# The last 128 examples through the perceptron: layer 1 plane by plane, layer 2 row by row, relus shared

### What is the reference?

```python
e = jnp.stack([tbl_0[ids[:, 0]], ..., tbl_31[ids[:, 31]]], axis=1)   # (2048, 32, 128)
dot = jnp.einsum('bnd,bmd->bnm', e, e)
iu, ju = jnp.triu_indices(32, k=1)
z = dot[:, iu, ju]                                                   # (2048, 496)
h = jnp.concatenate([z, dense_ctx], axis=1)                          # (2048, 512)
h = jnp.maximum(h @ W_top1 + b_top1, 0.0)                            # (2048, 512)
h = jnp.maximum(h @ W_top2 + b_top2, 0.0)                            # (2048, 256)
y = h @ W_top3                                                       # (2048, 1)
```

### Which lines change?

Only the last block's perceptron is touched.

- First half: same matmuls in the same banks, but VectorE does all six relus (as add and max in one instruction) instead of ACT. ACT goes from its stores straight to the wait for the stores and to its eight loads.
- Second half, layer 1: the loads of each plane have a semaphore of their own. TensorE waits for plane r and runs it against the four column groups, which accumulate in four PSUM banks that the look-ups and transposes no longer use. Layer 3 of the first half stands between plane 0 and plane 1.
- Second half, layer 2: row r (a relued column group of layer 1) goes against both output groups as soon as its relu is done, into the two banks of `dots`.
- Second half, relus: ACT does groups 0 and 2 of layer 1 and group 0 of layer 2, VectorE the others. The number of matmuls, loads and relus is unchanged.

```diff
--- before.py
+++ after.py
@@ -151,6 +151,10 @@
         hidden = [pb(f"hidden{n}", [P, H1]) for n in range(2)]
         looked = [pb(f"looked{n}", [P, 2, BS]) for n in range(BANKS)]
         y_ps = hidden[0][:, BS:BS + BLOCK_TILES]
+
+        last_y_ps = hidden[1][:, BS:BS + 1]
+        last1 = [looked[0][:, 0, 0:P], looked[1][:, 0, 0:P], looked[2][:, 0, 0:P], trans[:, 0, :]]
+        last2 = [dots[:, at:at + P // FEATS, :].rearrange("p t m -> p (t m)") for at in (0, QT // 2)]
 
         ids_loaded = sem("ids_loaded")
         lookup_ids_loaded = sem("lookup_ids_loaded")
@@ -179,7 +183,12 @@
         moved_act = sem("moved_act")
         moved_dve = sem("moved_dve")
         dots_stored = sem("dots_stored")
-        pairs_loaded = [sem(f"pairs_loaded{h}") for h in range(2)]
+        pairs_loaded = sem("pairs_loaded")
+        last_loaded = [sem(f"last_loaded{r}") for r in range(PLANES)]
+        last1_out = sem("last1_out")
+        last2_out = sem("last2_out")
+        relu_dve = sem("relu_dve")
+        relu_last = sem("relu_last")
         layer_out = sem("layer_out")
         relu_done = sem("relu_done")
         y_out = sem("y_out")
@@ -204,7 +213,7 @@
                 src = bass.AP(tensor=spread.tensor, offset=half_no(k, h0) * QUADS * QUAD + (d + 1) * QT,
                               ap=[[ROW + QT, FEATS], [QUAD, halves * QUADS], [1, QT]])
                 queue.dma_start(pairs[rows:rows + 32, d // 4, h0 * P:(h0 + halves) * P].rearrange(
-                    "p (q t) -> p q t", t=QT), src).then_inc(loaded, DMA)
+                    "p (q t) -> p q t", t=QT), src).then_inc(loaded[d // 4], DMA)
 
         block = ctx.enter_context(nc.Block())
 
@@ -238,16 +247,16 @@
                     if k > 1:
 
                         sp.wait_ge(layer_out, (C1 + C2) * (k - 2) + C1)
-                    load_slabs(sp, k - 1, 0, 2, range(0, SLABS, 2), pairs_loaded[0])
+                    load_slabs(sp, k - 1, 0, 2, range(0, SLABS, 2), PLANES * [pairs_loaded])
                 if k < LAST:
                     load_rows(k + 1)
                 store_dots(sp, k, 0, range(QUADS))
             sp.wait_ge(dots_stored, (half_no(LAST, 0) + 1) * QUADS * DMA)
             sp.wait_ge(layer_out, (C1 + C2) * (LAST - 1) + C1)
-            load_slabs(sp, LAST, 0, 1, range(SLABS), pairs_loaded[0])
+            load_slabs(sp, LAST, 0, 1, range(SLABS), PLANES * [pairs_loaded])
             store_dots(sp, LAST, 1, (0, 1))
             sp.wait_ge(dots_stored, BLOCKS * BLOCK_TILES * QUADS * DMA)
-            load_slabs(sp, LAST, 1, 1, range(0, SLABS, 2), pairs_loaded[1])
+            load_slabs(sp, LAST, 1, 1, range(0, SLABS, 2), last_loaded)
 
             sp.wait_ge(y_moved, BLOCKS + 2)
             sp.dma_start(out.rearrange("(p t) o -> p (t o)", t=TILES), y_sb[:]).then_inc(stored, DMA)
@@ -338,6 +347,9 @@
             def move_results(n, y, dst):
                 dve.wait_ge(y_out, n + 1)
                 nc.vector.tensor_copy(dst, y).then_inc(y_moved, 1)
+
+            def relu(ps, dst, bias, done=relu_dve):
+                nc.vector.tensor_scalar(dst, ps, bias, 0.0, ALU.add, ALU.max).then_inc(done, 1)
 
             dve.sem_inc(y_moved)
             dve.wait_ge(first_rows_loaded, DMA)
@@ -382,8 +394,19 @@
                     make_onehots(k + 1, 2, slice(1, None))
                     make_onehots(k + 1, EARLY, slice(0, 1))
                 move_dots(k, 1)
-            for h in range(2):
-                move_results(LAST + h, y_ps[:, h:h + 1], y_sb[:, 2 * LAST + h:2 * LAST + h + 1])
+            for c in range(C1):
+                dve.wait_ge(layer_out, (C1 + C2) * LAST + (c + 1))
+                relu(hidden[c % 2][:, HALVES[0]], h1T[:, c, HALVES[0]], b1_sb[:, c:c + 1], relu_done)
+            for c in range(C2):
+                dve.wait_ge(layer_out, (C1 + C2) * LAST + (C1 + c + 1))
+                relu(hidden[c][:, HALVES[0]], h2T[:, c, HALVES[0]], b2_sb[:, c:c + 1])
+            move_results(LAST, y_ps[:, 0:1], y_sb[:, 2 * LAST:2 * LAST + 1])
+            for c in range(1, C1, 2):
+                dve.wait_ge(last1_out, c + 1)
+                relu(last1[c], h1T[:, c, HALVES[1]], b1_sb[:, c:c + 1])
+            dve.wait_ge(last2_out, 2)
+            relu(last2[1], h2T[:, 1, HALVES[1]], b2_sb[:, 1:2])
+            move_results(LAST + 1, last_y_ps, y_sb[:, 2 * LAST + 1:2 * LAST + 2])
 
         @block.scalar
         def _(act):
@@ -473,7 +496,7 @@
                         if k > 1:
 
                             act.wait_ge(layer_out, (C1 + C2) * (k - 2) + C1)
-                        load_slabs(act, k - 1, 0, 2, range(1, SLABS, 2), pairs_loaded[0])
+                        load_slabs(act, k - 1, 0, 2, range(1, SLABS, 2), PLANES * [pairs_loaded])
                 relu(k - 1, 0)
                 move_turned(k, 0, GROUPS - 1)
                 relu(k - 1, 1)
@@ -500,14 +523,14 @@
             move_turned(LAST, 1, 4)
             move_dots(LAST, 1)
             store_dots(act, LAST, 1, (2, 3))
-            for u in range(C1):
-                relu(LAST, u, HALVES[0])
             act.wait_ge(dots_stored, BLOCKS * BLOCK_TILES * QUADS * DMA)
-            load_slabs(act, LAST, 1, 1, range(1, SLABS, 2), pairs_loaded[1])
-            for u in range(C1, C1 + C2):
-                relu(LAST, u, HALVES[0])
-            for u in range(C1 + C2):
-                relu(LAST + 1, u, HALVES[1])
+            load_slabs(act, LAST, 1, 1, range(1, SLABS, 2), last_loaded)
+            for c in range(0, C1, 2):
+                act.wait_ge(last1_out, c + 1)
+                nc.scalar.activation(h1T[:, c, HALVES[1]], last1[c], ACT.Relu, bias=b1_sb[:, c:c + 1]
+                                     ).then_inc(relu_last, 1)
+            act.wait_ge(last2_out, 1)
+            nc.scalar.activation(h2T[:, 0, HALVES[1]], last2[0], ACT.Relu, bias=b2_sb[:, 0:1]).then_inc(relu_last, 1)
 
         @block.tensor
         def _(pe):
@@ -613,7 +636,7 @@
                 for i in range(EARLY, LOOKUPS):
                     turn(k, 0, i - EARLY + 1)
                     look_up(k, i)
-                pe.wait_ge(pairs_loaded[0], SLABS * DMA * k)
+                pe.wait_ge(pairs_loaded, SLABS * DMA * k)
 
                 pe.wait_ge(y_moved, k)
                 layer1(k - 1, 0)
@@ -658,20 +681,39 @@
             turn(LAST, 1, 4)
             for part in range(PARTS):
                 dot(LAST, 1, part)
-            pe.wait_ge(pairs_loaded[0], SLABS * DMA * BLOCKS)
+            pe.wait_ge(pairs_loaded, SLABS * DMA * BLOCKS)
             pe.wait_ge(y_moved, BLOCKS)
             for c in range(C1):
                 layer1(LAST, c, HALVES[0])
             for c in range(C2):
                 layer2(LAST, c, HALVES[0])
-            layer3(LAST, (0,))
-            pe.wait_ge(pairs_loaded[1], SLABS * DMA)
-            pe.wait_ge(y_moved, BLOCKS + 1)
-            for c in range(C1):
-                layer1(LAST + 1, c, HALVES[1])
+
+            for r in range(PLANES):
+                pe.wait_ge(last_loaded[r], 4 * DMA)
+                for c in range(C1):
+                    inst = nc.tensor.matmul(last1[c], w1_sb[:, r, c * P:(c + 1) * P], pairs[:, r, HALVES[1]],
+                                            start=(r == 0), stop=(r == PLANES - 1))
+                    if r == PLANES - 1:
+                        inst.then_inc(last1_out, 1)
+                if r == 0:
+                    pe.wait_ge(relu_dve, C2)
+                    for c in range(C2):
+                        inst = nc.tensor.matmul(y_ps[:, 0:1], h2T[:, c, HALVES[0]], w3_sb[:, c:c + 1],
+                                                start=(c == 0), stop=(c == C2 - 1))
+                    inst.then_inc(y_out, 1)
+            for r in range(C1):
+                pe.wait_ge(relu_dve if r % 2 else relu_last, C2 + r // 2 + 1 if r % 2 else r // 2 + 1)
+                for c in range(C2):
+                    inst = nc.tensor.matmul(last2[c], w2_sb[:, r, c * P:(c + 1) * P], h1T[:, r, HALVES[1]],
+                                            start=(r == 0), stop=(r == C1 - 1))
+                    if r == C1 - 1:
+                        inst.then_inc(last2_out, 1)
+            pe.wait_ge(relu_last, C1 // 2 + 1)
+            pe.wait_ge(relu_dve, C2 + C1 // 2 + 1)
             for c in range(C2):
-                layer2(LAST + 1, c, HALVES[1])
-            layer3(LAST + 1, (1,))
+                inst = nc.tensor.matmul(last_y_ps, h2T[:, c, HALVES[1]], w3_sb[:, c:c + 1],
+                                        start=(c == 0), stop=(c == C2 - 1))
+            inst.then_inc(y_out, 1)
 
 
 def slab_rows():
```

### What does the profiler show before the change?

How to read it: one execution, slowest core, us unless ns; L and a number is a source line. 1 busy time by engine, 2 the same in 40 slices (tenths; PEclk the granted TensorE clock), 3 DMA queues, 4 the chain that set the end, 5 groups by cost and what they waited for, 6 DMA issues and landing times.

```text
span 456.1 us, 14884 instructions
## 1 busy us (share of the span) xinstructions
PE 394.8 (87%) x6544; PEld 360.5 (79%) x6544; DVE 187.9 (41%) x479; ACT 124.9 (27%) x259; POOL 325.5 (71%) x324
## 2 busy tenths in 40 slices
PE   0387799999799989999799979999899988999566
PEld 0387688988799879888699869998799877987455
DVE  3699473743064432753064431553145432520000
ACT  2244322222122331323222321232222322223212
POOL 4788777777777777777777777777777777777300
PEclk9999999999899999999999998999999999999799
DMA  7888631733136131633136131452327231342330
GB/s 197 217 220 222 243 108 50 145 119 98 53 101 167 46 98 52 143 116 98 52 94 170 47 98 52 111 148 57 93 60 173 80 98 52 103 89 65 90 73 6
DMA packets 53415, 49.05 MB, mean 108 GB/s; under 512 B 42796, under 2 KB 43116, under 8 KB 53256
## 3 DMA queue, kind: packets, MB, share of 16 engines
q1 hardware_dynamic: 25720, 24.48, 19.7%
q0 software_dynamic: 10240, 20.99, 17.5%
q10 hardware_dynamic: 17424, 3.17, 3.9%
HBM read 40.15 MB, written 8.58 MB: 107 GB/s over the span
## 4 chain that ended last, share of the span: by engine, by line
POOL 55%; issue 18%; PE 12%; DMA 7%; DVE 4%; ACT 1%; ACTq 1%; POOLq 0%; SPq 0%
POOL gathered L269 55%; PE looked L526 5%; DMA place<-tbl 4%; PE dots L555 3%; DVE low L305 2%; DVE onehot L327 1%; PE trans L539 1%; PE hidden L565 1%; DMA first_rows_sb<-first_rows 1%; DMA gathered<-tbl,rows_all 1%; ACT high L395 1%; DMA counts_sb<-row_counts 1%; ACTq L206 1%; DMA pairs<-spread 1%; PE hidden L572 0%
## 5 line engine op out<-in xcount | busy, mean ns | idle before, releaser
L269 POOL DMA_INDIRECT gathered<-tbl,rows_all x320 | 325.3, 1016 | 101.8 <-issue 96.0
L526 PE MATMUL looked<-onehot,high 125*128 125x256 f32 x816 | 208.1, 294 | 24.4 <-DVE onehot L327 24.1
L526 PE MATMUL looked<-onehot,low 125*128 125x256 f32 x816 | 201.6, 286 | 0.0
L526 PEld LDWEIGHTS looked<-onehot,high 125*128 125x128 f32 x816 | 158.7, 194 | 27.2 <-DMA eye_sb<-eye 18.7
L526 PEld LDWEIGHTS looked<-onehot,low 125*128 125x128 f32 x816 | 159.0, 195 | 0.0
L327 DVE TENSOR_SCALAR onehot<-row_sb 125x512 fp32r<-125x512 f16 (+1 forms) x416 | 149.4, 429 | 15.6 <-PE looked L526 15.4
L539 PE MATMUL trans<-eye_sb,gathered 128*128 128x128 f32 x320 | 51.4, 284 | 26.0 <-DMA gathered<-tbl,rows_all 20.1
L403 ACT COPY embT<-trans 128x512 f32<-128x512 f32 x80 | 47.1, 589 | 88.8 <-PE trans L539 62.0
L411 ACT COPY embT<-looked 128x256 f32<-128x256 f32 x96 | 33.3, 398 | 129.3 <-PE looked L526 124.3
L539 PEld LDWEIGHTS trans<-eye_sb,gathered 128*128 128x128 f32 x320 | 36.2, 144 | 34.6 <-issue 25.1
L565 PE MATMUL hidden<-pairs,place 128*128 128x256 f32 (+1 forms) x288 | 61.6, 360 | 1.7 <-DMA pairs<-spread 1.5
(11 more groups left out here) (15 smaller groups left out, 39.1 us busy)
## 6 DMA issues: line engine op xcount, KB each, us to landing
spread<-dots_sb SPq DMA_DIRECT2D x62, 128.0 KB
row_sb<-lookup_rows SPq DMA_DIRECT2D x7, 768.0 KB
gathered<-tbl,rows_all POOLq DMA_INDIRECT x320
place<-tbl SPq DMA_DIRECT2D x9, 448.0 KB
pairs<-spread SPq DMA_DIRECT2D x56, 32.0 KB
pairs<-spread ACTq DMA_DIRECT2D x56, 32.0 KB
place<-tbl SPq DMA_DIRECT2D x3, 560.0 KB
place<-w SPq DMA_DIRECT2D x1, 1024.0 KB
```

What stands on the lines that cost most here:

```text
L269: nc.gpsimd.indirect_dma_start(out=gathered[:, n % SLOTS, j, :], out_offset=None, in_=tables[f], in_offset=bass.IndirectOffsetOnAxis(ap=ro ...
L526: inst = nc.tensor.matmul(looked[i % BANKS][:, j - 2 * i, :], part[0:RP, cols], onehot[0:RP, place, j - 2 * i, :], start=(c == 0 and j == ...
```

### How fast was the old version?

| what | before |
|---|---|
| time, median of 3 runs | 458.08 us (456.76 to 462.0) |
| the profiled execution's own time | 457.94 us |
| its span | 456.1 us |
| busy: PE, PEld, POOL, DVE, ACT | 394.8, 360.5, 325.5, 187.9, 124.9 us |
| granted TensorE clock, mean | 0.984 |
| chain that ended last, whole span | POOL 55%, issue 18%, PE 12%, DMA 7%, DVE 4% |
| 436.60 to 441.30 us: PE busy, clock | 4.10 us, 1.00 |
| 441.30 to 446.67 us: PE busy, clock | 2.66 us, 1.00 |
| 446.67 to 454.30 us: PE busy, clock | 6.50 us, 1.00 |
| last dots moved to SBUF | 435.86 to 436.55 us |
| last gather issued | 426.58 us |

### What happened to the run time?

New time over old: 0.9923, so faster.

The changed kernel took 455.13 us (median of 19 runs, 453.3 to 458.83) where the kernel before took 458.54 us beside it (19 runs, 456.14 to 464.84): ratio 0.9923, 95% interval 0.9895 to 0.995. That is 3.4 us less, and the interval allows 2.3 to 4.8. The profiled execution has a span of 453.8 us, against 456.1 before. Every ratio in this document is to the kernel before as it ran in the same session, over the fast runs alone, and times of different sessions are compared by it: the kernel before had a median of 461.49 us beside the first four experiments and 461.31 beside the last two.

What follows compares the result with a forecast made beforehand. Only the tail, one chain from loads to final copy, can pay: copy at 450.8 instead of 454.12 saves 3.3 us (three-plane wait, two relu gaps, earlier loads), giving 454.8 us, 8 in 10 within 453.0 to 457.0.

Steps and rivals of the forecast that it cites:

- The earlier loads: Last half's loads: without the relu ahead, both queues begin at about 440.43; last landing 0.5 us earlier, about 446.15.
- That TensorE, not the landing, would start plane 3: Last half's layer 1: TensorE's earlier matmuls, not the last landing, set plane 3's start, at 446.8.
- the copy would come at much the same time either way: Final copy: at 450.8, or 450.4 if planes land so late that TensorE waits again.
- The end of the first half's layer 2: TensorE ahead of plane 0: ends the first half's layer 2 at 443.40, as in the profile before.
- The blocks of matmuls: Last half on TensorE: 0.96 us per plane, about 0.5 for first half's layer 3, 2.05 for layer 2.
- VectorE's relu no slower than ACT's: Relus in the tail: VectorE's taken to be no slower than ACT's 0.37 us.
- The landings: Last half's loads: land 1.8 us or a little more after issue, the first plane at 443.1 to 443.4.
- The way to the slower side: Loop, dots and first half: shifted "issue" stalls or slow VectorE PSUM relus give 459.5 us; slower by over 1% 0.04.

Runs made afterwards that it cites:

- the first four experiments: All-planes wait 458.26 us, first half's layer 1 relus on ACT 456.07, layer 3 later 456.46 (changed kernel); first half's relus on VectorE 459.16 (kernel before).
- the last two: Changed kernel with planes and early loads kept but relus and layer 2 as before, 456.39 us; changed kernel unedited, second profile, one execution 455.43 us.

### Why was the prediction right, and where two of its steps were off?

The forecast was 454.8 us, 3.3 us below the 458.08 us of before; measured were 455.13 us, 3.4 us below the 458.54 us of the kernel before that ran beside it. The mechanism held: TensorE works while the rest of the loads land. That the number came so close is in part luck, as two steps were off in opposite directions and the interval of the measured gain, 2.3 to 4.8 us, is wide. The stretch that the change touches, from the first load issue of the last half to the last copy, became 3.0 us shorter in one profile of the changed kernel (13.69 to 10.68) and 2.3 in the other (11.36).

**Main cause.** TensorE now works through the planes of the last half while the rest of them land, where it used to wait for the last one. With that part alone undone, so that TensorE waited for all four planes before layer 1, the kernel took 458.26 us, a ratio of 0.9963 to the kernel before beside it against 0.9923 for the full change. In the profiles, TensorE then waited for the loads until 5.52 us after the first of them was issued, and the stretch from the first half's layer 2 to the last copy grew from 9.06 to 12.45 us. Of these 3.39 us, 1.60 are a slower clock in its layer 1 (5.44 us in place of 3.84, at a granted clock of 0.69), so the overlap itself is worth about 1.8 us, or 1.6 when counted from the first load issue (13.89 - 1.60 - 10.68).

**The other parts.** With the relu sharing and the row-by-row layer 2 undone together, the same stretch was 0.73 us longer, though the time, 456.39 us at a ratio of 0.9908, showed no loss. The earlier loads, put alone into the kernel before, shortened the time from the first load issue to the last copy from 13.69 to 13.26 us, 0.43 us. Added up, 1.8 + 0.73 + 0.43 = 3.0 us, and the stretch from the first load issue to the last copy did shrink by 13.69 - 10.68 = 3.0 us between the two profiles. That the two agree is not proof: the three parts were measured on two different stretches, at different clocks and in one profile each, and they lean on each other, as the next point shows.

**That TensorE, not the landing, would start plane 3: right.** The profile shows TensorE without a gap from 442.71 to 450.63 us. Two runs confirm it. Taking the first half's layer 3 out from between the planes, to a later gap, shortened the stretch from the first half's layer 2 to the last copy by 0.45 us. With the first half's four layer 1 relus put back on ACT, ahead of its eight loads, these loads came 1.47 us behind SyncE's and 1.21 us later against that layer 2 than in the changed kernel, and the stretch grew by only 0.27. So the gain from earlier loads was real for the old order, where the last landing started layer 1, and is mostly slack in the new one; the forecast had already said that the copy would come at much the same time either way.

**The end of the first half's layer 2: too early by 0.7 us.** The forecast took it from the profile of before, 2.97 us after the first load issue. It came 3.67 us after it, and 4.35 in a second profile. The step that failed is the unspoken one that the first half's layer 1 would run as before: it took 5.29 us at a granted clock of 0.71, not 4.30 us at 1.00. In the kernel before with only the first half's relus moved to VectorE, this layer took 5.38 us and nothing of that reached the end, because TensorE waited 0.64 us for the landing behind it. With the new order TensorE is the limit, and this layer's length reaches the end. An estimate: at the full clock the layer would end about 1.45 us earlier (3.84 in place of 5.29), and the landings would take over as the limit. The last plane could then start about 5.52 us after the first load issue, as layer 1 did in the run that waited for all planes, and the copy 3.88 us later (447.89 to 451.77), 9.4 us in all in place of 10.68.

The kernel before as it stood was not safe from this clock either. There ACT issued its eight loads behind this layer's four relus, 0.51 us behind SyncE's at the full clock; with the same order on ACT and the layer at 0.69 of the clock, they came 1.47 us behind. An estimate from these two: in an execution of the kernel before with the low clock in that layer, the stretch from the first load issue to the last copy would be about 1 us longer than the profiled 13.69. So the relus on VectorE may be worth more in such executions than the 0.43 us; no profile of the kernel before shows one.

**The blocks of matmuls: too long by about 0.4 us.** From the end of the first half's layer 2 to the last copy the forecast had 450.8 - 443.4 = 7.4 us, and the trace has 451.77 - 444.76 = 7.0. A quarter of layer 1's 3.84 us is 0.96, but a plane took 0.67 + 0.22 = 0.89 us and the next layer began behind it without a pause. A row of such a block lasts 0.275 us and the next begins about 0.11 us behind it (six in 0.67 us), so the time of a block in a timeline holds some 0.2 us in which only its last row is still running. The sixteen rows of layer 2 take 2.05 us by themselves and added 1.85 behind a plane. The two misses partly cancelled: the forecast had 10.4 us from the first load issue to the last copy, and the two profiles of the changed kernel have 10.68 and 11.36.

**VectorE's relu no slower than ACT's: right,** 0.35 us against 0.37 for 128 x 128 from PSUM.

**The landings.** Issue to landing was forecast at 1.8 us or a little more and shows 1.6 to 2.2 us. The Trainium skill, "DMA: Bandwidth & Descriptors", Anatomy of one DMA, gives about 2.0 us as the fixed cost of a DMA, told there for GpSimd's path; these 16 KB loads from the queues of SyncE and ACT come out near it. In the kernel before, 2.43 us passed from ACT's last issue (444.20) to its landing, and the old order waited them out in full.

**The way to the slower side** (shifted stalls of the instruction stream, or slow relus in PSUM) did not come about as a loss. The gap marked "issue" (TensorE waits for nothing that the profile shows) ahead of its last 23 dots was 1.15 us before and 2.16 and 1.30 us in two profiles of the changed kernel. It was 1.66 us in the kernel before with only the relus moved, where TensorE's program is that of before. So it moves between executions by as much as a third of the gain; with one profile of the kernel before, whether the change adds to it stays open.

### What carries over to other kernels?

When the last tile's operand arrives in pieces, put the pieces on the outer loop and the output groups, each in a PSUM bank that has become free, on the inner one: the work left behind the last landing falls from the whole layer to one piece. Then ask what the limit has become: here it moved from the loads to TensorE, so that the loads had slack (ACT's could come 1.21 us later for 0.27 us), while the matmuls that stood between the pieces and could be done in a later gap (0.45 us) cost their full time. In sizing such a chain, take the spacing of matmuls for all but the last (here 0.11 us a row, and 0.275 for the last), and read the granted clock of the stretch before taking over its duration.

### What did the runs show of the hardware that was not expected?

The granted clock of TensorE fell and rose at different places in the same code. Over the first half's layer 1 it was 1.00 in the one profile of the kernel before (4.30 us), 0.71 and 0.69 in two of the changed kernel (5.29 and 5.47 us), and in its four variants 0.69 three times (5.39 to 5.47 us) and 0.59 once (6.28 us). It was also 0.70 in the kernel before with only the relus moved (5.38 us), where TensorE's own instructions are those of before. So TensorE's new order is not needed for it; nor are the relus on VectorE, since one of the variants at 0.69 had this layer's relus on ACT. The full clock was seen in one profile of eight, and the low one may be as common in the kernel before; with one profile of that kernel and none of the changed one at the full clock, this stays open.

A wait of 0.97 us for the loads was followed by the clock's lower level, 0.50, over most of the next layer 1 in the variant that waits for all planes; the wait in the same place, 0.69 and 0.64 us, was followed by 1.00 in the kernel before and in its variant with moved relus. The order plane by plane has no such wait, and in both profiles of the changed kernel the clock stayed at 1.00 there; how often it falls in the old order these profiles can't say.
